# Four stacked graph layers: the GRU candidate's input products moved behind the next slot's first reset products

## The edit

In TensorE's order, the three matmuls of the candidate's input part of a slot no longer stand at the end of that slot's gates, but in the next slot, between the hidden part and the input part of that slot's reset gate. The transposes and products that stood behind them in the slot (`PRE_IN`, `POST_Y`, `POST_X3T`) now come ahead of them. In ScalarE's order, the tanh moves from near the end of a slot to the head of the next, ahead of that slot's reset sigmoid; only the copy of `POST_X3T` changes its place against it. One wait is added ahead of the rounding of the aggregate, for the candidate's products that read the buffer before. GpSimd's and VectorE's orders stay.

```diff
-CAND_LAG = 0
+CAND_LAG = 1
...
             def slot(b, t):
+                for m, u in earlier(b, t, CAND_LAG):
+                    ge(act, cg_ps, S * m + u + 1)
+                    ge(act, h_done, S * m + u - 1)
+                    act.activation(c_s[:, u % 2], p_n[u % 2][:, :], ACT.Tanh, bias=bi[:, 2:3], scale=down[:, 2:3])\
+                        .then_inc(cand_ready, 1)
                 if live(b):
                     ge(act, r_ps, S * b + t + 1)
...
                 for m, u in following(b, t):
                     ge(act, agg_ps, S * m + u + 1)
+                    ge(act, cg_ps, S * m + u - 1)
                     act.activation(agg_hi[:, u % 2], p_agg[:, :], ACT.Copy).then_inc(agg_hi_ready, 1)
...
-                for m, u in earlier(b, t, CAND_LAG):
-                    ge(act, cg_ps, S * m + u + 1)
-                    ge(act, h_done, S * m + u - 1)
-                    act.activation(c_s[:, u % 2], p_n[u % 2][:, :], ACT.Tanh, bias=bi[:, 2:3], scale=down[:, 2:3])\
-                        .then_inc(cand_ready, 1)
...
                     split3(p_r, u_hi[:, 0], u_lo[:, 0], hh, hl, True, False)
+                for m, u in earlier(b, t, CAND_LAG):
+                    ge(pe, t_done, S * m + u + 1)
+                    split3(p_n[u % 2], v_hi[:, u // G, 2], v_lo[:, u // G, 2], agg_hi[:, u % 2], agg_lo[:, u % 2],
+                           False, True, onto=True).then_inc(cg_ps, 1)
...
-                for m, u in earlier(b, t, CAND_LAG):
-                    ge(pe, t_done, S * m + u + 1)
-                    split3(p_n[u % 2], v_hi[:, u // G, 2], v_lo[:, u // G, 2], agg_hi[:, u % 2], agg_lo[:, u % 2],
-                           False, True, onto=True).then_inc(cg_ps, 1)
                 for p, g in due(b, t, PRE_IN, 1):
```

## The program it belongs to

```python
def gru_cell(m, h, w_ih, w_hh, b_ih, b_hh):
    i_r, i_z, i_n = split(m @ w_ih.T + b_ih, 3)
    h_r, h_z, h_n = split(h @ w_hh.T + b_hh, 3)
    r = sigmoid(i_r + h_r)
    z = sigmoid(i_z + h_z)
    n = tanh(i_n + r * h_n)
    return (1.0 - z) * n + z * h

# layer 1 (of 0 to 3)
A = (adj != 0)
h = x
for l in range(5):
    m = einsum('bnd,de->bne', h, weight[l])
    agg = einsum('bij,bid->bjd', A, m)
    h = gru_cell(agg, h, w_ih, w_hh, b_ih, b_hh)
```

## The kernel as it stood

| | before |
|---|---|
| median of 3 runs | 1073.83 us (1072.92 to 1073.98) |
| the profiled execution | 1072.79 us, span 1071.1 us |
| TensorE (PE) busy | 967.8 us, 90% |
| ScalarE (ACT) busy | 877.7 us, 82% |
| VectorE (DVE) busy | 858.5 us, 80% |
| GpSimd (POOL) busy | 786.2 us, 73% |
| mean granted clock of TensorE | 0.971 |
| chain that ended last | PE 40%, POOL 20%, DVE 19%, issue 9%, ACT 8% |

### Its profile

One profiled execution on the slowest core, in us unless ns is written; L12 is line 12 of the kernel. 1 busy time (PEld: TensorE's weight loads), 2 busy tenths in 40 slices (PEclk: granted clock), 3 DMA queues, 4 the chain that ended last, 5 costly groups with the idle time before them and its releaser, 6 DMA issues.

```text
span 1071.1 us, 20957 instructions
## 1 busy us (share of the span) xinstructions
PE 967.8 (90%) x6252; PEld 608.0 (57%) x6252; DVE 858.5 (80%) x2742; ACT 877.7 (82%) x1993; POOL 786.2 (73%) x1070
## 2 busy tenths in 40 slices
PE   3588999999899999999899999999899998999965
PEld 1444545576556755566455755666455764666455
DVE  2656688978988889878988889879889789868665
ACT  3687889888998789888898889987898888976643
POOL 2566797958886897958978698858978688865462
PEclk9679999999999999999999999999999999999968
DMA  5054333324633345234533345233553242234201
GB/s 120 11 118 98 91 80 90 90 51 98 129 51 80 80 92 120 62 74 100 110 69 80 70 101 127 41 88 92 100 97 81 56 103 50 50 78 101 59 1 40
DMA packets 233536, 86.44 MB, mean 81 GB/s; under 512 B 173905, under 2 KB 225233, under 8 KB 233425
## 3 DMA queue, kind: packets, MB, share of 16 engines
q1 hardware_dynamic: 231968, 84.38, 35.9%
q10 hardware_dynamic: 1456, 0.72, 0.3%
HBM read 17.90 MB, written 8.39 MB: 25 GB/s over the span
## 4 chain that ended last, share of the span: by engine, by line
PE 40%; POOL 20%; DVE 19%; issue 9%; ACT 8%; DMA 2%; SPq 1%; DVEq 0%; POOLq 0%; ACTq 0%
POOL hs_st L526 5%; POOL d_s L444 5%; DVE res L848 3%; PE p_b L1020 3%; PE p_b L1021 3%; PE p_a L1042 3%; DVE h_st L792 3%; DVE p_z L788 3%; PE p_agg L984 3%; POOL deg_pre L532 3%; PE p_a L897 3%; PE p_n L963 3%; DVE st L725 2%; PE p_r L967 2%; PE p_r L964 2%
## 5 line engine op out<-in xcount | busy, mean ns | idle before, releaser
L526 POOL TENSOR_TENSOR hs_st<-h_st,hs_st 128x512 f16<-128x512 f32 x128 | 149.4, 1167 | 163.3 <-ACT hs_st L631 163.3
L778 DVE SCALAR_TENSOR_TENSOR p_n<-p_n,bias_hn,r_s 128x512 f32<-128x512 f32 x160 | 120.9, 756 | 118.6 <-ACT r_s L580 118.5
L444 POOL TENSOR_TENSOR d_s<-h_st,c_s 128x512 f32<-128x512 f32 x128 | 162.5, 1270 | 31.0 <-ACT c_s L651 30.9
L580 ACT ACTIVATE r_s<-p_r,bias_rz,down 128x512 f32<-128x512 f32 x160 | 124.8, 780 | 6.5 <-PE p_r L967 6.3
L626 ACT ACTIVATE p_z<-p_z,bias_rz,down 128x512 f32<-128x512 f32 x160 | 119.6, 748 | 11.3 <-PE p_z L967 9.9
L651 ACT ACTIVATE c_s<-p_n,bi,down 128x512 f32<-128x512 f32 x160 | 123.8, 774 | 0.3 <-PE p_n L967 0.3
L631 ACT ACTIVATE hs_st<-h_st 128x512 f16<-128x512 f32 x128 | 80.1, 626 | 48.6 <-DVE h_st L792 48.5
L788 DVE TENSOR_TENSOR p_z<-p_z,d_s 128x512 f32<-128x512 f32 x160 | 110.5, 691 | 6.0 <-POOL d_s L444 4.8
L792 DVE TENSOR_TENSOR h_st<-p_z,c_s 128x512 f32<-128x512 f32 x160 | 110.7, 692 | 5.5
L782 DVE TENSOR_TENSOR agg_lo<-p_agg,agg_hi 128x512 f16<-128x512 f32 x160 | 109.2, 683 | 4.2 <-ACT agg_hi L587 2.0
L573 ACT ACTIVATE res<-res,ln 128x128 f32<-128x128 f32 x256 | 105.4, 493 | 8.6 <-POOL ln L488 4.9
(11 more groups left out here) (206 smaller groups left out, 2906.7 us busy)
## 6 DMA issues: line engine op xcount, KB each, us to landing
x_in<-in_x_dram SPq DMA_DIRECT2D x32, 256.0 KB, 3.5
adj_in<-in_adj_dram SPq DMA_DIRECT2D x32, 256.0 KB, 2.9
x_post<-x_pre SPq DMA_DIRECT2D x32, 256.0 KB, 2.5
adjT_post<-adjT_pre SPq DMA_DIRECT2D x32, 256.0 KB, 2.6
out_dram<-v SPq DMA_DIRECT2D x32, 256.0 KB, 2.5
n_st<-hs_st SPq DMA_TRANSPOSE x128, 3.1
hs_first<-n_first SPq DMA_TRANSPOSE x32, 3.7
res<-in_L_gnn_weight_dram ACTq DMA_DIRECT2D x1, 320.0 KB, 5.5
```

The costliest lines, as they stand in the source:

```text
L444: pool.tensor_tensor(d_s[:, u % 2], h_old[:, u % G], c_s[:, u % 2], ALU.subtract).then_inc(d_ready, 1)
L526: pool.tensor_tensor(hs_st[:, u % G, 1], h_st[:, u % G], hs_st[:, u % G, 0], ALU.subtract)\
L580: act.activation(r_s[:, t % 2], p_r[:, :], ACT.Sigmoid, bias=bias_rz[:, 0:1], scale=down[:, 0:1])\
L778: dve.scalar_tensor_tensor(out=p_n[t % 2][:, :], in0=p_n[t % 2][:, :], scalar=bias_hn[:, 0:1], in1=r_s[:, t % 2], op0=ALU.add, op1=ALU.mul ...
```

## Forecast, written ahead of the run

TensorE and ScalarE were taken to pace the kernel together where the change acts. From 1073.8 us, 11 us off for the filled stall and 1 us back for the late tanh gave 1063.8, said as 1063 us, range 1046 to 1080.

## Measured

Slower: a run takes 2.4% more time than it did.

| | before | after |
|---|---|---|
| median | 1073.43 us (1072.92 to 1073.98, 4 runs) | 1098.55 us (1097.77 to 1100.01, 4 runs) |
| ratio | | 1.0236, 95% interval 1.0222 to 1.0249 |
| span of the profiled execution | 1071.1 us | 1096.7 us |
| PE busy | 967.8 us | 986.5 us |
| mean granted clock of TensorE | 0.971 | 0.962 |

The forecast was 1063 us, faster; the time is 25 us above the kernel before and above the range.

A forecast was written before the change was run, and what follows sets the result against it.

The forecast's parts named there:

- the stall before the candidate's input products: TensorE waits there for VectorE's reset-gate multiply, 31.1 us over the span; three reset products would fill some 22 us.
- half of the 22 us it filled: Of the TensorE stall filled by the next slot's reset products, half was taken as on the end-setting path: 11 us off.
- a mean of 0.9 us: Mean TensorE stall ahead of the candidate's input products, from 23 stalls in 300 us; reset products would fill 0.64 us.
- moving the products costs nothing on TensorE: In TensorE's order, the sum held no cost for the moved candidate products; its only deduction was 1 us.
- 1 us for the late tanh: On ScalarE, tanh and reset sigmoid wait 0.1 to 0.2 us in tighter slots, mostly off the path: 1 us against the gain.
- a late tanh was the strongest danger: On ScalarE, late tanh delays state update and reset sigmoid: 16 us, 1090 us without TensorE gain; chance of slower 0.19.
- the 0.1 us that was priced: In the slower case, the late tanh's delay in each of 160 slots, costing 16 us.
- the reset gate's product has a whole slot to spare: After the change the reset gate has a whole slot until its product is needed, so most tanh delay is off path.

## Looking back

### Why the prediction was wrong

It forecast 1063 us, 10 us faster, from a kernel at 1073.8 us. The change made it 25 us slower: 1098.55 us, ratio 1.0236. The main cause is TensorE's own order: the three moved products had covered the time in which other engines still read the PSUM bank `p_a`, and without them TensorE waits for those readers, 2.45 us a batch in slots 7 to 13 and, with the low clock that follows the longest wait, 2.1 us in slots 3 to 6. Step by step:

**That the stall before the candidate's input products would go: right.** It fell from 31.1 to 3.4 us of idle over the span.

**That half of the 22 us it filled lay on the path, 11 us of gain: wrong in size.** With the candidate late only in the nine slots that have nothing at their end, the kernel took 1070.3 us against 1073.24, a gain of 0.33% or 3 us. The stall was summed over the whole span in matmul time and then spread by a mean of 0.9 us read in weight-load time. By slot, most of it stood in slots 16 and 17, 1.3 us each in every full batch, and the change gave 0.8 us a batch back, in slots 15 and 16, and nothing in slot 17. The reset products that were to fill the stall wait there themselves, 0.5 and 0.8 us, until the reset sigmoid has read their bank. In slots 8 to 11 TensorE issued back to back, 7.50 us a slot, and had no such stall at all. In slots 3 to 5 the change shortens TensorE's steps by 1.2 us in sum, but there VectorE's chain sets the pace (27.05 us from slot 3 to slot 6's transposes in both kernels), and slot 6 takes it back as a longer wait.

**That moving the products costs nothing on TensorE: wrong, and this is the step that turned the sign.** The only cost in the prediction's sum was 1 us for the late tanh. The diff moves the three candidate products from ahead of the slot's last transposes to behind them, and the prediction priced only where they went, not what they had been covering. Two costs follow from this, and less the small gain they are the loss:

- In slots 7 to 13 the three products (0.65 us) had run while ScalarE copied the previous contents out of the bank that the transposes write. The copy starts no later after the change, 0.31 to 0.44 us behind the last product that wrote the bank in both kernels. With the three products gone, TensorE waits for that copy, 0.32 us in each of slots 7 to 11 and 0.43 us in 12 and 13, 2.45 us a batch and some 15 us in six full batches. With the candidate late in these seven slots alone the kernel took 1087.11 us against 1073.49. With the whole change, but three other products (the next slot's reset products) put into the gap, slots 8 to 13 had their old length again in every full batch, slot 7 in the one whose clock held, and the kernel took 1079.91 us.
- In slot 6 the transposes wait for VectorE to read the bank. The wait came to stand at 4.09 us where it had been 1.33, with one block of work fewer ahead of it and one more behind it. The block behind is 0.65 us. TensorE's granted clock also fell, to 0.54 in the 3.4 us behind the long idle, 1.4 us in a steady batch. With only slot 6's candidate back in its place the kernel took 1087.32 us; with the change whole and 16 matmuls whose output is overwritten issued into the wait, the clock stayed at 1.00 and the kernel took 1089.96 us, 8.6 us less than 1098.55.

The sum by the steps of a steady batch: +2.45 (slots 7 to 13) + 2.12 (slots 3 to 6: 0.70 of order, 1.42 of clock) - 0.78 (slots 15 and 16) = +3.8 us. In the other five full batches the low clock reaches further into slots 6 and 7, so the six together are +14.8 us for the copies in slots 7 to 13, +4.3 for the order in slots 3 to 6, +10.8 for the clock (the steps that came back when the wait was filled with matmuls) and -4.7 for slots 15 and 16: 25.3 before rounding, of the 25.6 us between the two spans.

**That a late tanh was the strongest danger, with 1090 us: the time was nearer, by luck; the mechanism was not the one.** The tanh did come to wait for TensorE, 20.8 us in all, 0.13 us a slot, close to the 0.1 us that was priced. But those waits follow from TensorE's own: with the next slot's reset products put ahead of the transposes the tanh was as late in its order, waited 3.8 us in all, and slots 8 to 13 lost nothing. With matmuls of no use also holding the clock at 1.00 in that order, the kernel took 1073.99 us against 1073.49, with the tanh late in every slot. That the reset gate's product has a whole slot to spare after the change was read correctly.

The point could have been seen in the profile before. Its waits list the transposes as waiting for readers of their bank (1.3 us on VectorE, in one slot of a batch), and the timeline shows ScalarE's copy ending 0.5 us before the transposes start, while exactly the three moved products run. The Trainium skill ("TensorE: Matmul & The Clock Gate", section "Step-by-step: what each phase is for") says that only weight loads are pulled ahead and that matmuls stay in program order. The trace agrees: in slot 6, 4.09 us went by with the next slot's reset products standing behind the transposes and not starting, and with those products put ahead they ran before that wait.

### What to carry to other kernels

When instructions leave a place on an in-order engine, price what they covered there, not only the stall that they leave: look at who must finish reading the buffer of the instruction that now moves up, and when. Judge a stall slot by slot; its sum over the span says nothing of the slots in which the engine has none, and a stall taken from an engine that another one paces comes back in the next wait. Where a lag helps in some slots and hurts in others, apply it by slot: here late in nine slots of 20 gave 0.33%, late in all of them cost 2.4%.

### What the hardware showed that was not expected

Idle time on TensorE cost more than its length. After 4.09 us of idle the matmuls stood 0.43 us apart and not 0.22 for 3.4 us, 1.4 us of loss beyond the wait itself, and filling the wait with matmuls of no use made the kernel 8.6 us faster. After a wait of 2.95 us it went either way in one and the same execution: 0.43 us apart in the batch at 459 us, 0.22 us apart in the batch at 337 us; of six such waits in that execution (2.91 to 2.95 us) five were followed by the low clock. Waits of 1.33 us, one in each batch of the kernel before, were never followed by it: its clock was 1.00 from 100 to 1000 us. A stall of 2.95 us goes with scatter in the time of the kernel: with it the runs lay between 1068.2 us, at a mean granted clock of 0.974, and 1081.34 us, at 0.960, where the kernel before had 1071.27 to 1075.15 beside them.
